# Statistics of the last input slabs: GpSimd's all-reduce replaced by small matmuls and VectorE steps

### What is the reference?

```python
def _gn(v, G=4, eps=1e-05):
    B_, C_, H_, W_ = v.shape
    g = v.reshape(B_, G, C_ // G, H_, W_)
    m = jnp.mean(g, axis=(2, 3, 4), keepdims=True)
    s = jnp.var(g, axis=(2, 3, 4), keepdims=True)
    return ((g - m) / jnp.sqrt(s + eps)).reshape(v.shape)
# each layer L:  h = gelu(einsum(slab, w1[e]) + b1[e]);  out = einsum(h, w2[e]) + b2[e]   (layers 1, 2 have no bias)
x = x + _L0_conv_ref(_gn(x), L0_conv_w1, L0_conv_b1, L0_conv_w2, L0_conv_b2)
x = x + _L1_conv_ref(_gn(x), L1_conv_wi, L1_conv_wo)
x = x + _L2_conv_ref(_gn(x), L2_conv_wi, L2_conv_wo)
x = x + _L3_conv_ref(_gn(x), L3_conv_w1, L3_conv_b1, L3_conv_w2, L3_conv_b2)
```

### What was edited?

A fourth job is added to the list of jobs, for slabs 4 to 7 of both images. PE gets two small matmuls for it (one 16 columns wide after tile 46, one ahead of tile 51's hidden sum), DVE its deviations at the end of group 2 and its variances in group 3, and POOL one power step in group 3. POOL's copy, two partition_all_reduce and the small steps around them are left out for layer 0.

```diff
--- before.py
+++ after.py
@@ -178,8 +178,8 @@
 
         PAIR_ORDER = [0, 4, 1, 5, 2, 6, 3, 7]
 
-        X_JOBS = [(0, 1, 0, 2), (1, 2, 0, 2), (0, 2, 2, 4)]
-        X_JOB_STATS = [2, 4, 8]
+        X_JOBS = [(0, 1, 0, 2), (1, 2, 0, 2), (0, 2, 2, 4), (0, 2, 4, 8)]
+        X_JOB_STATS = [2, 4, 8, 16]
 
         block = ctx.enter_context(nc.Block())
 
@@ -309,12 +309,9 @@
 
             def group_means(layer, high):
 
-                if layer == 0:
-                    pool.wait_ge(x_stats, S)
-                else:
-                    pool.wait_ge(r_stats, S * (layer - 1) + (12 if layer == 1 and high == 0 else 8 + 8 * high))
+                pool.wait_ge(r_stats, S * (layer - 1) + (12 if layer == 1 and high == 0 else 8 + 8 * high))
                 a = 4 * high
-                nc.gpsimd.tensor_copy(g_mv[:, :, :, :], (r_mv if layer else x_mv)[:, :, a:a + 4, :])
+                nc.gpsimd.tensor_copy(g_mv[:, :, :, :], r_mv[:, :, a:a + 4, :])
                 pool.drain()
                 nc.gpsimd.partition_all_reduce(g_sum[:, :, :, :].rearrange("p h s t -> p (h s t)"),
                                                g_mv[:, :, :, :].rearrange("p h s t -> p (h s t)"), P, ADD)
@@ -362,8 +359,6 @@
             pool.wait_ge(x_taken, 1)
             normalise(0, 1)
             for g in range(G - 1):
-                if g == 3:
-                    group_means(0, 1)
                 if g > 0:
                     lo_part(g, 1, w1_half, w1_rounded, w1_ready)
                     lo_part(g, 1, w2_half, w2_rounded, w2_ready)
@@ -382,7 +377,7 @@
                     x_deviation(2)
                     pool.wait_ge(x_taken, 6)
                 if g == 3:
-                    group_deviations(1)
+                    x_deviation(3)
                     pool.wait_ge(x_taken, S - 2)
                 normalise(g + 1, 0)
                 normalise(g + 1, 1)
@@ -499,12 +494,12 @@
             for n in range(len(TILES) + LAG):
                 if n >= LAG:
                     second(n - LAG)
-                if n in (3, PER + 3):
-                    spread_vars({3: 1, PER + 3: 2}[n])
+                if n in (3, PER + 3, 3 * PER + 3):
+                    spread_vars({3: 1, PER + 3: 2}.get(n, 3))
                 if n < len(TILES):
                     hidden(n)
-                if n in (2, 14):
-                    spread_means({2: 1, 14: 2}[n])
+                if n in (2, 14, 3 * PER - 2):
+                    spread_means({2: 1, 14: 2}.get(n, 3))
 
 
         @block.scalar
@@ -771,10 +766,10 @@
                         x_statistics(m + i - 8)
                     if i in (12, 13):
                         turn_x(m + i - 10)
-                if g == 0 and i == 15:
-                    x_deviations(2)
-                if g == 1 and i == 3:
-                    x_variances(2)
+                if g in (0, 2) and i == 15:
+                    x_deviations(2 + g // 2)
+                if g in (1, 3) and i == 3:
+                    x_variances(2 + g // 2)
                 if g > 0:
                     if i == 1:
                         evict(g - 1, 1)
```

### What does the profiler show before the change?

The page is one execution under the profiler, slowest core; times in us unless marked ns, Lnnn a source line. Parts: engine busy times, 40 slices in busy tenths (PEclk is TensorE's granted clock), DMA queues, the critical chain, the costliest instruction groups (busy, mean ns, idle before and its releaser), DMA issues.

```text
span 1428.4 us, 16167 instructions
## 1 busy us (share of the span) xinstructions
PE 1410.3 (99%) x6311; PEld 1171.3 (82%) x6311; DVE 586.4 (41%) x943; ACT 734.4 (51%) x1178; POOL 629.1 (44%) x411
## 2 busy tenths in 40 slices
PE   8999799999999999999999999999999999999998
PEld 7888588888888888888888888888888888888888
DVE  7767243433433434433334334334334333333343
ACT  4555355555554445544455544455445555555554
POOL 5434263434734455245452544425443473344520
PEclk9999899999999999999999999999999999999999
DMA  9551111112101112110211111111111331223311
GB/s 231 111 103 35 54 46 43 40 49 59 59 30 46 43 59 59 57 33 30 59 60 59 38 44 38 59 59 59 31 45 45 89 88 46 73 61 89 89 30 30
DMA packets 115181, 85.02 MB, mean 60 GB/s; under 512 B 65552, under 2 KB 98464, under 8 KB 115104
## 3 DMA queue, kind: packets, MB, share of 16 engines
q1 hardware_dynamic: 114368, 83.77, 21.5%
q10 hardware_dynamic: 736, 0.21, 0.1%
HBM read 75.58 MB, written 8.39 MB: 59 GB/s over the span
## 4 chain that ended last, share of the span: by engine, by line
PE 96%; issue 1%; SPq 1%; POOLq 1%; POOL 0%; DVE 0%; DMA 0%; ACT 0%; DVEq 0%
PE out_ps L430 16%; PE hid_ps L412 16%; PE out_ps L431 16%; PE out_ps L432 16%; PE hid_ps L414 16%; PE hid_ps L413 16%; SPq L212 1%; POOLq L321 1%; POOL w_lo L293 0%; DMA resid<-x 0%; POOLq L318 0%; SPq L195 0%; ACT w_hi L528 0%; DVE blocks L691 0%; DVE x_dev L630 0%
## 5 line engine op out<-in xcount | busy, mean ns | idle before, releaser
L654 DVE TENSOR_TENSOR h_lo<-hid_ps,h_hi 128x512 fp32r<-128x512 f32 (+1 forms) x520 | 354.6, 682 | 816.4 <-ACT hid_ps L523 816.3
L293 POOL TENSOR_TENSOR w_lo<-w_raw,w_hi 128x1024 fp32r<-128x1024 f32 x127 | 307.3, 2420 | 507.5 <-ACT w_hi L528 503.6
L412 PE MATMUL hid_ps<-xn_hi,w_hi 128*128 128x512 f32 (+1 forms) x1040 | 402.2, 387 | 10.0 <-POOL w_lo L293 9.4
L430 PE MATMUL out_ps<-h_hi,w_hi 128*128 128x512 f32 (+1 forms) x1040 | 402.0, 387 | 0.3 <-DVE h_lo L654 0.3
L414 PE MATMUL hid_ps<-xn_hi,w_lo 128*128 128x512 f32 (+1 forms) x1040 | 401.7, 386 | 0.0
L413 PE MATMUL hid_ps<-xn_lo,w_hi 128*128 128x512 f32 (+1 forms) x1040 | 401.6, 386 | 0.0
L431 PE MATMUL out_ps<-h_lo,w_hi 128*128 128x512 f32 (+1 forms) x1040 | 401.6, 386 | 0.0
L432 PE MATMUL out_ps<-h_hi,w_lo 128*128 128x512 f32 (+1 forms) x1040 | 401.4, 386 | 0.0
L522 ACT ACTIVATE h_hi<-hid_ps,b_cols 128x512 fp32r<-128x512 f32 (+1 forms) x264 | 178.7, 677 | 327.8 <-PE hid_ps L414 327.8
L522 ACT ACTIVATE h_hi<-hid_ps 128x512 fp32r<-128x512 f32 x256 | 153.2, 598 | 351.7 <-PE hid_ps L414 351.7
L412 PEld LDWEIGHTS hid_ps<-xn_hi,w_hi 128*128 128x128 f32 x1040 | 195.5, 188 | 50.0 <-POOL w_lo L293 9.9
(11 more groups left out here) (72 smaller groups left out, 309.5 us busy)
## 6 DMA issues: line engine op xcount, KB each, us to landing
w_raw<-w SPq DMA_DIRECT2D x128, 512.0 KB, 4.0
out<-blocks SPq DMA_DIRECT2D x60, 128.0 KB, 2.6
resid<-x SPq DMA_DIRECT2D x24, 128.0 KB, 5.1
blocks<-x SPq DMA_DIRECT2D x24, 128.0 KB, 3.5
blocks<-x SPq DMA_DIRECT2D x2, 512.0 KB, 4.4
x<-x SPq DMA_DIRECT2D x8, 128.0 KB, 4.7
out<-blocks SPq DMA_DIRECT2D x6, 64.0 KB, 1.8
out<-blocks ACTq DMA_DIRECT2D x2, 64.0 KB, 2.2
```

Source lines behind the costliest of these rows:

```text
L293: nc.gpsimd.tensor_tensor(lo, raw, hi.bitcast(F32), ALU.subtract).then_inc(ready, 1)
L412: nc.tensor.matmul(o, w1_hi[:, c, cols], hi, start=(c == 0), stop=False)
L430: nc.tensor.matmul(o, w2_hi[:, k, c, :], hi, start=(k == 0), stop=False)
L654: nc.vector.tensor_tensor(h_lo[:, n % LAG, 0:t1 - t0], hid_ps[:, n % LAG, 0:t1 - t0], h_hi[:, n % LAG, 0:t1 - t0].bitcast(F32), ALU.subtra ...
```

### How long did it take before?

| what | before |
|---|---|
| time, median of 3 (lowest to highest) | 1430.14 us (1428.77 to 1430.14) |
| the profiled execution: its time, its span | 1430.19 us, 1428.4 us |
| PE busy | 1410.3 us, 99% of the span |
| POOL busy | 629.1 us, 44% |
| DVE busy | 586.4 us, 41% |
| ACT busy | 734.4 us, 51% |
| chain of waits, by engine | PE 96%, issue 1%, SP's queue 1%, POOL's queue 1% |
| idle of PE before the first hidden matmul (L412) | 10.0 us, of which 9.4 us ended by POOL w_lo L293 |
| idle of PE before all five other wide matmul lines | 0.3 us together |

### Faster or slower?

The edit saved 0.75% of the run time.

| what | before | after |
|---|---|---|
| time, median (lowest to highest) | 1430.08 us (1428.77 to 1430.14), 4 runs | 1418.89 us (1418.71 to 1419.59), 4 runs |
| ratio after / before, 95% interval | | 0.9925 [0.9908, 0.9942] |
| span of the profiled execution | 1428.4 us | 1417.8 us |
| busy PE / DVE / POOL | 1410.3 / 586.4 / 629.1 us | 1408.1 / 587.6 / 626.2 us |

The account below looks back on a forecast made before the run. PE, busy for 99% of the span, was taken to bound the kernel. 1430.1 - 9.6 (wait) - 2.3 (low clock) + 0.6 (small matmuls) = 1418.8 us, expected between 1417.2 and 1420.8.

Parts of the forecast that it names:

- PE bounds the kernel, and almost its only idle time past the start is one wait: Whole kernel: PE busy for 99% of the span; in group 3 it stops from 155.96 to 165.79 us.
- The wait came from the block of means on POOL, ahead of that low part, and without it the low part is in time: Group 3: means held POOL 17.2 us ahead of w1's low part; without them 9.6 us of wait come back.
- The all-reduce of the variances was hidden: Last slabs' variances on POOL: the all-reduce that also goes was hidden, so the sum has no term for it.
- The low clock behind the wait, 2.3 us: PE, 165.79 to 170.82 us: twelve matmuls took 5.03 us, 2.72 at full clock; another 2.3 us come back.
- Two small matmuls at 0.3 us each: Added on PE's path whole: 0.3 us each, 0.6 us together.
- The way to the other side: PE's new wait for all sixteen statistics: DVE crowded in group 2's second half: PE could stop, lose its clock, about 1431 us; slower by over 0.2%: 0.02.

### Why was the prediction right, and which terms were off?

The change was forecast at 1418.8 us and measured at 1418.89. Its steps in turn:

- **PE bounds the kernel, and almost its only idle time past the start is one wait.** Right. Before, PE stopped for 9.6 us in group 3, for the low part of w1 (what is left of the float32 weights when their rounded high part is taken off). After, it does not stop there.
- **The wait came from the block of means on POOL, ahead of that low part, and without it the low part is in time.** Right, and this is the main cause of the measured 11.2 us. The block, GpSimd's all-reduce for the means of the last slabs and the short steps around it, had held POOL for 17.2 us; after, the low part waits only for ACT's rounding and ends at 155.38 us, 2.1 us before PE reads it. With the means alone replaced the kernel took 1418.56 us; with the variances alone, 1430.13. With 14 plain passes of POOL (16.8 us) put where the block had stood, and no all-reduce in layer 0, it took 1429.95. So what cost was POOL being late for one reader of PE.
- **The all-reduce of the variances was hidden.** Right, but with little room. Its block holds POOL for some 16 us behind the low parts, and with it kept and the means replaced, the low part for group 4 was ready under 3 us ahead of PE. With nothing replaced and both blocks behind the low parts, a wait of 13.6 us appeared at group 4 and the kernel took 1433.77 us against 1429.22 of before. So moving the means there was not enough. Other places were not tried.
- **The low clock behind the wait, 2.3 us.** The mechanism was right for the profiled execution: the granted clock was 0.53 from 166.0 to 170.8 us before, and 1.00 there after. At that level, 1.2 GHz against 2.4, wide matmuls started 0.43 us apart, not 0.227. As the price of such a wait in general 2.3 us stands at the upper end of what the runs show. Twelve matmuls take 2.72 us at full clock. Behind a wait of 9.2 us, with the variances alone replaced, they took 4.28 us, 1.6 more; behind 8.9 us, with the plain passes, 4.36, also 1.6 more; behind 13.6 us, with the block of means moved, 5.01, 2.3 more. The Trainium skill, "TensorE: Matmul & The Clock Gate", in its section "Wait — 56ns, not 53.3ns?", gives 426.7 ns from start to start for 512 columns at 1.2 GHz, which this trace bears out at 0.43 us; for 2.4 GHz it gives 215.7 ns, and here 20 wide matmuls in a row (143.00 to 147.54 us after) took 4.54 us, 227 ns each. The measurement decides.
- **Two small matmuls at 0.3 us each.** Mis-sized by little: 0.24 us each, 0.5 together. The record of 0.29 us for the pair at 154.57 us overlaps the next wide matmul, which starts at 154.71.
- **The way to the other side: PE's new wait for all sixteen statistics.** It did not come. DVE had finished the last statistic at 138.56 us and PE reached the small matmul at 142.09, 3.5 us later. DVE's own new steps, 1.2 us for deviations and 0.6 for variances, fell into its idle time.

9.6 + 2.3 - 0.5 makes 11.4 us; the medians differ by 11.2, and the two profiled spans by 10.6, for the most part because the execution after was 0.7 us behind by 23 us, in a part that the change does not touch. That the forecast came within 0.1 us is partly luck: runs of one kernel differ by 1 to 2 us.

### What carries over to other kernels?

Where one engine is busy for 99% of the span, look for the few places at which it stops, and ask of the engine named there what stood ahead of the awaited instruction in its order. Here the worth of the change was that wait and the low clock behind it, not the busy time that is saved. Before moving such a block, add up what the engine has to do until its next reader: here one block fitted behind the low parts, and two did not. A sum over partitions of eight or sixteen columns cost a PE that is already streaming 0.24 us as a matmul with a constant matrix, and DVE 0.6 to 1.2 us of short steps, against some 15 us of a GpSimd all-reduce; the Trainium skill, "GPSIMD Engine Reference", section 4.1, sends reductions along partitions to GpSimd, and for sums this narrow the runs here say otherwise.

### What did the runs show of the hardware?

**The all-reduce's record is not its cost.** In the trace of before it shows 0.44 us of busy time for the means, but the step ahead of it began at 146.16 us and the step behind it at 161.51, with 6.99 and 7.72 us around it put down to "issue". It takes eight or sixteen numbers per partition. At its 14 places in that trace, 13.7 to 15.7 us lie between the end of the step ahead and the start of the step behind. Whoever goes by busy time sees 3% of it.

**A stretch of low clock near the start comes and goes, and what it costs depends on where it falls.** In the first 16 us PE waits for a low part that DVE makes. In the kernel after, as profiled, the wait was 1.46 us and the clock was low when PE went on (0.74 us, then starts 0.43 us apart; granted clock 0.50 from 16.2 to 19.2 us):

```profile
15.74 0.74 PE L407 MATMUL hid_ps<-xn_hi,w_hi 128*128 128x512 f32 x1 [1.46 <-DVE w_lo L716]
16.28 0.63 PE L408 MATMUL hid_ps<-xn_lo,w_hi 128*128 128x512 f32 x1
```

With the means alone replaced, a wait of the same length was followed by full clock, and so it was with the variances alone replaced:

```profile
15.82 0.47 PE L408 MATMUL hid_ps<-xn_hi,w_hi 128*128 128x512 f32 x1 [1.45 <-DVE w_lo L718]
16.13 0.39 PE L409 MATMUL hid_ps<-xn_lo,w_hi 128*128 128x512 f32 x1
```

In the kernel before, a stretch about as long came earlier, ahead of that wait: the granted clock was 0.50 from 10.4 to 13.3 us. PE reached its first wide matmul at 14.26 us, against 13.32 after, but the wait then took only 0.54 us, and both went on at 15.74 us:

```profile
15.74 0.47 PE L412 MATMUL hid_ps<-xn_hi,w_hi 128*128 128x512 f32 x1 [0.54 <-DVE w_lo L721]
```

So the mean granted clock of the first 20 us was 0.91 in both, but of the two only the kernel after lost time by it: the wait hid the stretch of before. With one of the two halves replaced that mean was 1.00. The runs do not show what brings the low clock on; it need not be the wait, as before shows. By tile 3's hidden sum the six profiles lie within 0.7 us of each other (22.30 to 22.99 us), so a forecast for a kernel with such a start should not claim to be finer than about 1 us.
